# The first linear solve of a decoder layer: another split of its columns between VectorE and GpSimd, and another order around it

## The diff under test

GpSimd takes 28 columns of the first solve instead of 20, and splits its larger updates in two, so that it leaves out part of the entries below the diagonal. The first two pivot reciprocals of its columns move into and behind the scans, and each later one stands two steps ahead in VectorE's program. The forget gates of the first batch row stay in the PSUM bank of their projection instead of `fgt` in SBUF, which leaves three banks instead of four to the replicas. TensorE transposes, and ScalarE copies, all key diagonals before the context's keys and values. GpSimd's `cE` is computed after the solve.

```diff
--- before.py
+++ after.py
@@ -139,7 +139,7 @@
 
 
         U = Akk[:].rearrange("p k (j g) -> p k j g", g=G)
-        GV = G - 20
+        GV = G - 28
         tmp = sb("tmp", [P, 24 * G])
         zeros = tmp[:, 0:512]
         rpiv = sb("rpiv", [P, G])
@@ -222,8 +222,8 @@
 
 
         FRONT = (["k", "q", "ksum", "zb", "zf", ("rep", 0), ("rep", 1), "gh", ("rep", 2), ("rep", 3), ("rep", 4), "g2",
-                  "qT", ("rep", 5), ("rep", 6), "qss", ("rep", 7), ("tr", 0), ("tr", 1), ("rep", 8), ("rep", 9),
-                  ("tr", 2), ("tr", 3), ("rep", 10), ("tr", 4), ("rep", 11), ("rep", 12)],
+                  "qT", ("rep", 5), ("rep", 6), "qss", ("rep", 7), ("tr", 0), ("tr", 1), ("rep", 8), ("tr", 2),
+                  ("rep", 9), ("tr", 3), ("tr", 4), ("rep", 10), ("rep", 11), ("rep", 12)],
                  ["k", "q", "ksum", "zb", "zf", "qT", "gh", "qss", "g2"] + [("rep", n) for n in range(NR)]
                  + [("tr", d) for d in range(NK)])
         KEPT = 4
@@ -236,8 +236,12 @@
                 kind, n = item
                 if b:
                     return 1 + n % 3 if kind == "rep" else (6, 7, 2, 3, 1)[n]
-                return (n + 3) % 4 if kind == "rep" else (7, 4)[n % 2]
+                return (3, 0, 1)[n % 3] if kind == "rep" else (7, 4)[n % 2]
             return FRONT[1].index(item) % 2 if b else FIRST_BANKS[item]
+
+        def forget(b):
+
+            return fgt[:] if b else PS[:, FIRST_BANKS["zf"], :]
 
         def factor_row(k):
 
@@ -289,6 +293,8 @@
                 if kind == "rep" and b and n >= KEPT:
                     return "rep_sb", n - KEPT + 1
                 return ("rep_used", NR * b + n + 1) if kind == "rep" else ("m_ready", state_read(b, n))
+            if item == "zf" and not b:
+                return "kv_ready", DH
             return {"q": "qcp_ready", "qT": "qsq_ready", "qss": "qinv_ready", "k": "kcp_ready", "zb": "beta_ready",
                     "zf": "f_ready", "ksum": "kinv_ready", "gh": "ghc_ready", "g2": "gate_ready"}[item], b + 1
 
@@ -766,11 +772,11 @@
             pe.wait_ge(s["ld_attn"], 16 * (N_ATTN - N_FIRST))
             for item in FRONT[0][11:]:
                 front(0, item)
-                if item == ("tr", 1):
+                if item == ("tr", 4):
                     context_values()
-                elif item == ("rep", 8):
+                elif item == ("rep", 10):
                     context_keys(range(2))
-                elif item == ("tr", 2):
+                elif item == ("rep", 11):
                     context_keys(range(2, NQ))
 
             for item in FRONT[1][:9]:
@@ -933,7 +939,7 @@
                 act.wait_ge(s["zb_ready"], b + 1)
                 step(A(beta, bank["zb"], ACT.Sigmoid), "beta_ready")
                 act.wait_ge(s["zf_ready"], b + 1)
-                step(A(fgt[:], bank["zf"], ACT.Sigmoid, bias=delta_col), "f_ready")
+                step(A(forget(b), bank["zf"], ACT.Sigmoid, bias=delta_col), "f_ready")
                 act.wait_ge(s["gh_ready"], b + 1)
                 copy(gateh, bank["gh"][0:DH, :], "ghc_ready")
                 if b:
@@ -1080,7 +1086,7 @@
             step(A(keysq[:], keysrw_sb[:, 0, :], ACT.Square), "keysq_ready")
             query_norms(0)
             regularised(0)
-            states(0, range(0, 3))
+            states(0)
 
             def context_keys(qds):
                 for qd in qds:
@@ -1094,10 +1100,7 @@
             copy(kE, PS[:, 6, 0:E], "kE_sb")
             act.wait_ge(s["vx_ready"], 1)
             copy(vx.rearrange("p k b n -> p (k b n)"), PS[:, 5, :], "vx_sb")
-            context_keys(range(2))
-            states(0, range(3, 5))
-            context_keys(range(2, NQ))
-            states(0, range(5, NM))
+            context_keys(range(NQ))
             front(1)
             query_norms(1)
 
@@ -1220,19 +1223,21 @@
             step(Gp.tensor_tensor(rcomb[:], rcomb[:], keysrw_sb[:, 1, :], ALU.add))
             step(Gp.tensor_copy(rcH[:], rcomb[:]))
             step(Gp.tensor_tensor(rcL[:], rcomb[:], f(rcH[:]), ALU.subtract), "rc_ready")
-            pool.wait_ge(s["kE_sb"], 1)
-            step(Gp.tensor_tensor(cE[:], rb_row, kE, ALU.subtract), "cE_ready")
-
             pool.wait_ge(s["m_ready"], NM)
             Ml, Ul, GL, LT = M[:, :, :, GV:], U[:, :, :, GV:], G - GV, (DH - 1) * GV
             for k in range(DH):
                 n = DH - 1 - k
                 pool.wait_ge(s["last_pivot"], k + 1)
                 step(Gp.tensor_tensor(Ul[:, k, k:, :], Ml[:, k, k + 1:, :], bc(rpiv[:, GV:], 1, n + 1), ALU.mult))
-                if n:
-                    upd = tmp[:, LT:LT + n * (n + 1) * GL].rearrange("p (i j g) -> p i j g", i=n, j=n + 1)
-                    step(Gp.tensor_tensor(upd, bc(Ml[:, k, k + 1:DH, :], 2, n + 1), bc(Ul[:, k, k:, :], 1, n), ALU.mult))
-                    step(Gp.tensor_tensor(Ml[:, k + 1:, k + 1:, :], Ml[:, k + 1:, k + 1:, :], upd, ALU.subtract), "last_rows")
+                cut = k + 1 + (n // 2 if n >= 5 else n)
+                for i0, i1 in ((k + 1, cut), (cut, DH)):
+                    ni, nj = i1 - i0, DH + 1 - i0
+                    if not ni:
+                        continue
+                    upd = tmp[:, LT:LT + ni * nj * GL].rearrange("p (i j g) -> p i j g", i=ni, j=nj)
+                    step(Gp.tensor_tensor(upd, bc(Ml[:, k, i0:i1, :], 2, nj), bc(Ul[:, k, i0 - 1:, :], 1, ni), ALU.mult))
+                    step(Gp.tensor_tensor(Ml[:, i0:i1, i0:, :], Ml[:, i0:i1, i0:, :], upd, ALU.subtract),
+                         "last_rows" if i1 == DH else "pool_chain")
             yl = Ul[:, :, DH - 1, :]
             for j in range(DH - 1, 0, -1):
                 upd = tmp[:, LT:LT + j * GL].rearrange("p (i g) -> p i g", i=j)
@@ -1241,6 +1246,8 @@
             pool.wait_ge(s["qinv_ready"], 1)
             step(Gp.tensor_tensor(xsol[:].rearrange("p (g i) -> p i g", i=DH)[:, :, GV:], yl,
                                   bc(qinv[:, 0, GV:], 1, DH), ALU.mult), "solved_last")
+            pool.wait_ge(s["kE_sb"], 1)
+            step(Gp.tensor_tensor(cE[:], rb_row, kE, ALU.subtract), "cE_ready")
             pool.wait_ge(s["vx_sb"], 1)
             for b in range(B):
                 step(Gp.tensor_tensor(Vm[:, b, :, 0:DH], vx[:, 0, b, :].rearrange("p (h k) -> p h k", h=H),
@@ -1367,7 +1374,7 @@
 
                 dve.wait_ge(s["rep_used"], NR * b + n + 1)
                 name, _ = scanned(b, n)
-                emit(V.tensor_tensor_scan(Akk[:, n, :] if n < NK else Akv[:, n - NK, :], fgt[:], added, 0.0,
+                emit(V.tensor_tensor_scan(Akk[:, n, :] if n < NK else Akv[:, n - NK, :], forget(b), added, 0.0,
                                           ALU.mult, ALU.add), name)
 
             places = (prod, flat(x2[:, 0]), flat(x2[:, 1]))
@@ -1396,6 +1403,9 @@
                             wait_scan(b, n - 2)
                         product(b, n + 1, places[(n + 1) % 3])
                     recurrence(b, n, places[n % 3])
+                    if n == NK + 2:
+                        last_pivot(0)
+                last_pivot(1)
                 dve.wait_ge(s["kv_ready"], DH * (b + 1))
 
             def states_copied(b):
@@ -1408,13 +1418,15 @@
                 dve.wait_ge(s["kxH_ready"], NQ)
                 tt(kxS[32:64], kx[32:64], f(kxS[32:64]), ALU.subtract, "kxS_ready")
 
+            def last_pivot(k):
+
+                dve.wait_ge(s["last_rows"], k) if k else dve.wait_ge(s["m_ready"], NM)
+                step(V.reciprocal(rpiv[:, GV:], M[:, k, k, GV:]), "last_pivot")
+
             def eliminate_first(k):
 
                 n = DH - 1 - k
                 row, rp = factor_row(k)
-                if k:
-                    dve.wait_ge(s["last_rows"], k)
-                step(V.reciprocal(rpiv[:, GV:], M[:, k, k, GV:]), "last_pivot")
                 if k == DH - 1:
                     row, rp = first_y[:, k:, :], PS[:, 4, DH * GV:(DH + 1) * GV]
                     dve.wait_ge(s["factors_kept"], k)
@@ -1427,6 +1439,8 @@
                     ni, nj = i1 - i0, DH + 1 - i0
                     if not ni:
                         continue
+                    if i1 == DH and k + 2 < DH:
+                        last_pivot(k + 2)
                     upd = first_upd[:, 0:ni * nj * GV].rearrange("p (i j g) -> p i j g", i=ni, j=nj)
                     tt(upd, bc(M[:, k, i0:i1, 0:GV], 2, nj), bc(row[:, i0 - 1 - k:, :], 1, ni), ALU.mult,
                        "factors_ready" if i1 == DH else "dve_chain")
```

## The computation

```python
def step(carry, inp):                     # over the 512 tokens
    h_kk, h_kv = carry
    qt, kt, vt, ft, bt = inp
    fexp = jnp.exp(ft)[..., None, None]   # forget gate
    bkt = bt[..., None] * kt
    h_kk = fexp * h_kk + jnp.einsum('bhi,bhj->bhij', bkt, kt)
    h_kv = fexp * h_kv + jnp.einsum('bhi,bhj->bhij', bkt, vt)
    A = h_kk + diag_lamb
    qs = cg_solve(A, qt, CG_ITERS)        # A is 8x8, one for each token and head
    ot = jnp.einsum('bhi,bhij->bhj', qs, h_kv)
    return ((h_kk, h_kv), ot)
```

## The kernel as it stood

| | |
|---|---|
| time, median of 3 | 385.86 us (384.03 to 386.95) |
| the profiled execution: its time, its span | 384.23 us, 382.5 us |
| granted TensorE clock, mean | 0.961 |
| PE (TensorE matmul) busy | 339.5 us (89%) |
| DVE (VectorE) busy | 304.5 us (80%) |
| ACT (ScalarE) busy | 234.3 us (61%) |
| POOL (GpSimd) busy | 167.4 us (44%) |
| chain that ended last | PE 70%, DVE 17%, ACT 8%, issue 3%, POOL 1% |

### One profiled run, no edit

The page is one execution under the profiler, slowest core; times in us unless marked ns, Lnnn a source line. Parts: engine busy times, 40 slices in busy tenths (PEclk is TensorE's granted clock), DMA queues, the critical chain, the costliest instruction groups (busy, mean ns, idle before and its releaser), DMA issues.

```text
span 382.5 us, 5340 instructions
## 1 busy us (share of the span) xinstructions
PE 339.5 (89%) x1712; PEld 241.7 (63%) x1712; DVE 304.5 (80%) x558; ACT 234.3 (61%) x416; POOL 167.4 (44%) x178
## 2 busy tenths in 40 slices
PE   8996644877979789999999998899899999999994
PEld 4353111233533558999777898459798888888874
DVE  3799999877999889999868787464586688888865
ACT  3574559325348475565378526674775878777864
POOL 4920876700500005343315189405557896345413
PEclk9999565899999999999999999999999999999998
DMA  6000000000310001131113234103323222332222
GB/s 196 31 0 3 0 0 1 0 0 3 110 56 0 2 0 53 59 108 59 56 57 123 99 110 170 54 2 110 112 82 88 83 81 86 110 111 76 65 55 57
DMA packets 19180, 23.59 MB, mean 62 GB/s; under 512 B 6696, under 2 KB 8640, under 8 KB 19152
## 3 DMA queue, kind: packets, MB, share of 16 engines
q1 hardware_dynamic: 19152, 23.25, 19.3%
HBM read 22.68 MB, written 0.56 MB: 61 GB/s over the span
## 4 chain that ended last, share of the span: by engine, by line
PE 70%; DVE 17%; ACT 8%; issue 3%; POOL 1%; ACTq 0%; DVEq 0%; POOLq 0%
PE PS L714 14%; PE PS L700 7%; PE PS L701 7%; PE PS L702 7%; PE PS L732 3%; PE PS L733 3%; PE PS L734 3%; PE PS L491 3%; DVE PS L1316 3%; PE PS L575 2%; PE PS L588 2%; DVE nmx L1528 2%; PE PS L554 2%; PE PS L542 2%; PE PS L581 2%
## 5 line engine op out<-in xcount | busy, mean ns | idle before, releaser
L1266 POOL TENSOR_TENSOR w1H<-wrep,onesq 128x512 fp32r<-128x512 f32 x32 | 41.5, 1297 | 165.5 <-PE PS L702 118.6
L1055 ACT ACTIVATE hid<-PS,b_sb 128x512 f32<-128x512 f32 x72 | 48.6, 687 | 46.1 <-PE PS L702 45.6
L714 PEld LDWEIGHTS PS<-wrep,hid 128*128 128x128 f32 x544 | 70.6, 191 | 6.5 <-issue 1.7
L714 PE MATMUL PS<-wrep,hid 128*128 128x128 f32 x544 | 71.7, 275 | 0.4 <-ACT hid L1055 0.4
L700 PE MATMUL PS<-x2H,w1H 128*128 128x512 f32 x126 | 55.2, 438 | 0.2 <-ACT hid L1055 0.2
L701 PE MATMUL PS<-x2L,w1H 128*128 128x512 f32 x126 | 49.5, 393 | 0.0
L702 PE MATMUL PS<-x2H,w1L 128*128 128x512 f32 x126 | 49.5, 392 | 0.0
L1730 DVE TENSOR_TENSOR OsbR<-PS,hidR 128x512 fp32r<-128x512 f32 x56 | 38.7, 691 | 12.8 <-ACT hidR L1069 11.1
L1065 ACT ACTIVATE PS<-PS,b_sb 128x512 f32<-128x512 f32 x56 | 37.1, 662 | 16.9 <-PE PS L702 12.8
L1268 POOL TENSOR_TENSOR w1L<-wrep,w1H 128x512 fp32r<-128x512 f32 x32 | 41.8, 1308 | 2.5
L491 PE MATMUL PS<-xT_sb,wrep 128*128 128x512 f32 x52 | 28.7, 659 | 8.7 <-ACT PS L895 5.1
(11 more groups left out here) (304 smaller groups left out, 704.0 us busy)
## 6 DMA issues: line engine op xcount, KB each, us to landing
wrep<-in_w1T SPq DMA_DIRECT2D x32, 256.0 KB, 2.8
wrep<-in_w2T SPq DMA_DIRECT2D x18, 256.0 KB, 2.6
gateT<-gate_rows SPq DMA_DIRECT2D x14, 256.0 KB, 3.2
Akk<-in_w2T SPq DMA_DIRECT2D x4, 256.0 KB, 3.8
Akv<-in_w2T SPq DMA_DIRECT2D x4, 256.0 KB, 3.9
M<-in_w2T SPq DMA_DIRECT2D x4, 256.0 KB, 3.6
xT_sb<-in_xT SPq DMA_DIRECT2D x2, 256.0 KB, 2.8
x_sb<-in_xTok SPq DMA_DIRECT2D x1, 512.0 KB
```

The source lines that it names most:

```text
L714: last = mm(PS[:, y_bank(u), t * P:(t + 1) * P], hid[:, u % 2, c, t * P:(t + 1) * P], w2_sb[:, u % 2, c, :], start=(c == 0), stop=(c == FC ...
L1055: A(hid[:, u % 2, c, :], PS[:, h_bank(b, n), :], ACT.Gelu, bias=b1_sb[:, u % 2, c:c + 1]).then_inc(s["gelu_ready"], 1)
L1266: Gp.tensor_tensor(chunks(w1H), chunks(w1_sb), bc(onesq[:], 1, FC), ALU.mult).then_inc(wh_ready[k], 1)
```

## A guess before measuring

VectorE was taken to bound the kernel where the change acts. The solution would come about 2.2 us earlier, but TensorE's transposes gain only 1.4 + 0.4 = 1.8 us: 385.86 - 1.8 = 384.0 us, range 382.3 to 385.7.

## Timing with the edit

The edit cost 0.95% of the run time.

The changed kernel is slower: 388.67 us (median of 10 runs, 387.77 to 390.25) against 385.08 us for the kernel before on the same chip (10 runs, 384.03 to 386.95), a ratio of 1.0095 with a 95% interval of 1.0077 to 1.0113.

What follows compares the result with a forecast made beforehand.

Steps and rivals of the forecast that it cites:

- GpSimd starts at about 28.4 us and its first step takes 7.0 us beside the scans: After the eighth scan: GpSimd's first step with 28 columns, five operations of about 7.0 us, ends near 35.6 us.
- The fear that it would run at half speed there: GpSimd's first step at half speed beside the scans: VectorE waits some 5.6 us, about 389.6 us; slower overall: 0.05.
- All of GpSimd's work takes about 34 us, so that it ends near 68.4 us: In the first solve: all GpSimd steps and substitution come to about 34 us, ending near 68.4 us.
- One pivot moves into the scans for 0.4 us, and a wait of 0.6 us there disappears: VectorE's scans before the elimination: one pivot added, 0.4 us, against a 0.6 us wait that disappears.
- VectorE loses 3.1 us of work: VectorE's elimination: it loses 8 of 44 columns, 374 entries of each handled, so 3.1 us go.
- VectorE pauses about 1.1 us for the third pivot: VectorE's elimination: it gains a pause of about 1.1 us for the third pivot.
- The last factors come only some 1.4 us earlier: End of the solve: last factors, releasing TensorE's replicas and warming matmuls, come some 1.4 us earlier; transposes gain about 1.8 us.
- What follows passes the difference on one to one: After the transposes of the solutions: a serial chain passes on the 1.8 us, giving 384.0 us.
- The strongest way to a slower kernel: GpSimd's first step at half speed beside the scans, VectorE waiting some 5.6 us: about 389.6 us; slower overall: 0.05.

## Review

### Why the prediction was wrong

The prediction was 384.0 us, a gain of 1.8 us (range 382.3 to 385.7 us), and the kernel took 388.67 us, 0.95% more than the kernel before. The main cause is ScalarE's chain, which the prediction left out of its sum. ScalarE has one program order. It must copy the factor rows of each elimination step out of PSUM before VectorE may reuse the bank two steps on, and between these copies it prepares the second batch row and the context keys. In the kernel before this chain was just fast enough: its last factor copy ended at 63.83 us and VectorE's next reciprocal started at 63.95 us. The change put a wait of 2.46 us for GpSimd ahead of the product that releases the first copy. The first copy went from 43.31 to 45.48 us and the last one ended at 67.37 us, and VectorE waited 0.62, 1.30 and 2.14 us for three of them. Of the 3.5 us by which the last copy was late, 2.2 us are the late release; the rest arose on the way, where TensorE's granted clock was 0.50 between 48 and 54 us instead of 0.78. Releasing the first copy ahead of that wait, with all else of the change kept, brought the kernel to 385.45 us, level with the kernel before (ratio 0.9994, 0.9969 to 1.0018). Keeping the late release but taking ScalarE's key copies from between the factor copies gave 385.13 us (0.9989, 0.9971 to 1.0007). Making the release late in the kernel before, with nothing else of the change, slowed it by 0.51% (0.34 to 0.67), about half of the change's loss; what makes up the other half was not isolated.

Point by point:

- **GpSimd starts at about 28.4 us and its first step takes 7.0 us beside the scans.** Right: 28.91 us, and 7.0 us. The fear that it would run at half speed there, which was to give 389.6 us, did not come true. The time came near that figure for another reason.
- **All of GpSimd's work takes about 34 us, so that it ends near 68.4 us.** The work was right: 34.7 us apart from its waits for pivots. The end does not follow from it: 28.4 + 34 is 62.4 us, so that 68.4 us holds some 6 us of waits that are not listed. GpSimd waited 7.8 us and ended at 71.43 us, still ahead of VectorE's 73.62 us.
- **One pivot moves into the scans for 0.4 us, and a wait of 0.6 us there disappears.** Right: the pivot took 0.30 us and the wait of 0.62 us was gone. The elimination started no earlier, as the first scan had started 0.5 us later (15.32 us against 14.81 us).
- **VectorE loses 3.1 us of work.** The mechanism was right. From the first reciprocal of its own columns to the end of its solution VectorE took 32.22 us before and 35.04 us after. Less its waits (0.23 us before; 2.46 + 0.24 + 0.62 + 1.30 + 2.14 = 6.76 us after), that is 31.99 and 28.28 us of work: 3.7 us went, 0.3 us of it a reciprocal that now stands ahead of the elimination.
- **VectorE pauses about 1.1 us for the third pivot, that is, for GpSimd's rows of its second step.** Too small: 2.46 us. GpSimd's row operation of that step took 1.79 us, since VectorE's subtraction on the key rows, with both inputs in SBUF, ran beside it. With that subtraction moved ahead of the pivot the operation took 0.60 us. The kernel did not gain by it (388.04 us, ratio 1.0090), because GpSimd then starts that much later. The Trainium skill, page "SBUF — State Buffer", section "Who interferes with whom", says that a VectorE instruction with two SBUF inputs contends with a GpSimd instruction that reads SBUF, while one with at most one SBUF input, outside the two-port modes, does not. The traces agree: 1.79 against 0.60 us here, and no stretch beside the scans and their products, which had one input in PSUM (560 elements took GpSimd 1.38 us there, and 1.38 us at 50.23 us in the elimination).
- **The last factors come only some 1.4 us earlier, which holds the gain to 1.8 us.** This is the step that failed. It let the last factors come when VectorE has them ready, and put the wait for ScalarE's copies at nothing. The last copy was held by ScalarE's own order and came 3.5 us later instead of 1.4 us earlier, and VectorE's waits for such copies came to 4.06 us. TensorE's replicas and the matmuls behind them came later with it (67.43 us, from 63.88 us).
- **What follows passes the difference on one to one.** Nearly. The transposes of the solutions came 2.9 us later. In the profiled execution another 1.25 us were lost beside the score maxima, where the granted clock was below 1.0. With VectorE's key-row subtraction moved ahead of the second pivot the chain was just as late and the clock there was 1.00, and the profiled execution still took 388.11 us, so the loss does not need the fall.

The strongest way to a slower kernel should have been this one: the product that signals ScalarE stands behind a wait. The rows for it were in the kernel before: ScalarE's last copy ended 0.12 us before its reader started, and ScalarE had hardly a gap from 54 us on.

That VectorE's work shrank by 3.7 us did not turn into a gain even where the release was put back or ScalarE's order was changed. There VectorE still waited for GpSimd's rows (2.94 us in all in the first case, 2.70 us in the second) and for ScalarE (1.04 and 0.93 us), and the transposes came within 0.2 us of the kernel before, counted from VectorE's first own reciprocal (32.46 and 32.09 us, against 32.28 us). Whether a version without both waits would be faster was not tried.

### What to carry to other kernels

Before a wait is moved in one engine's program, look at every signal that stands behind it, and ask who is released by it: a wait that looks cheap for its own engine can delay a third one. An engine whose copies end a tenth of a microsecond before they are needed is nearly on the path, even though the profile shows no wait for it; a late start of its chain is then paid for (here a release 2.2 us later, grown to 3.5 us on the way, led to waits of 4.06 us). Where an instruction that releases another engine stands behind a wait that it does not need, put it ahead: that alone brought this kernel from a ratio of 1.0095 to 0.9994.

### What the runs showed of the hardware

A 32x1232 subtraction of VectorE with both inputs in SBUF stretched a GpSimd operation from 0.60 to 1.79 us, while beside scans and products with one input in PSUM 560 elements took GpSimd 1.38 us, as they did later beside the elimination. A scan reads its gates from PSUM as fast as from SBUF (1.20 to 1.22 us for 512 elements in both kernels). The granted TensorE clock between 48 and 54 us was 0.78 before and 0.50 after, and the 2.17 us by which ScalarE's chain began late had grown to 3.7 us at the query norms. The eight small TensorE products on which those norms wait took 1.04 us before and 1.86 us after. So the length of a ScalarE chain that waits for sparse TensorE work changed with the granted clock, without any change to its instructions: from the first factor copy to the norms it took 13.05 us before and 14.62 us after. What lowered the clock was not isolated.
